# Similarities of batch b+2 made among the down products of batch b, and the attention steps around them reordered

### Which function is being tuned?

```
def xattn(h, adj_raw):                      # h = ctx, adj_raw = layernorm(x)
    Q = (h @ Wq.T) split in 4 heads; K = (h @ Wk.T) split in 4 heads
    sim = einsum('bhnd,bhmd->bnm', Q, K) / (sqrt(32) * 4)
    threshold = top_k(sim, int(512 * 0.3))[0][:, :, -1:]
    A = sigmoid(sim) * (sim >= threshold)
    A = (A + swapaxes(A, -1, -2)) * 0.5
    gamma = sigmoid(gamma_raw)
    return (1 - gamma) * adj_raw + gamma * A

def ffn(z):                                 # z = layernorm(x)
    scores = softmax(z @ gate_w.T); w, idx = top_k(scores, 2); w = w / sum(w)
    routed = sum over the two experts of w * ((silu(z @ w1[e]) * (z @ w3[e])) @ w2[e])
    shared = silu(z @ sw1) * (z @ sw3) @ sw2
    return routed + shared

x = x + xattn(ctx, layernorm(x))
x = x + ffn(layernorm(x))
```

### What was edited?

- PE stream: the similarities of batch 1 are made before the rows of batch 0 are transposed, those of batch b+2 after the first down step of batch b; the context of batch b+2 is transposed before the sixth up step and its query product made after it. The transposes of the masked matrix stand before the first down step instead of inside the second. The rows z are transposed tile by tile instead of column block by column block.
- Halvings: 1, 2, 1, 2 at steps 0 to 3 (before 1, 2, 2, 1); pick and the row statistics of x at step 3, rank and mask at step 4 (before: statistics ahead of step 0, pick at 4, rank and mask at 5), join at step 6 ahead of add_y.
- Normalised rows: two tiles on GpSimd and two on ScalarE (before four on GpSimd).
- Sync queue: the store of z of batch 0 is issued before the three expert weight loads that wait for the shared weights to be split.
- The squares of expert weights: ten on ScalarE between the tanh and the normalisation of batch 0, six at steps 6 to 9 of batch 0 (before all sixteen at steps 4 to 9).
- Discarded outputs of the counts and early squares go to SBUF instead of PSUM or the slot that they shared with the late squares; the similarities of batch 1 use banks 4 to 7, the others 0 to 3 (waits and buffers that only follow from this are cut below).

```diff
@@ -227,12 +231,15 @@
             return list(range(NT - n)), list(range(NT - n, NT))
-        AT_STEP = [1, 2, 2, 1]
+        AT_STEP = [1, 2, 1, 2]
+        PICK_STEP, MASK_STEP = len(AT_STEP) - 1, len(AT_STEP)
+        POOL_ROWS, ACT_ROWS = (0, 1), (2, 3)
         STEPS = SC + NT
-        SQUARES = [(0, s) for s in (4, 5, 5, 6, 6, 6, 6, 7, 7, 7, 7, 8, 8, 8, 8, 9)]
+        EARLY_SQUARES = 10
+        SQUARES = [None] * EARLY_SQUARES + [(0, s) for s in (6, 7, 7, 8, 8, 9)]
         assert len(SQUARES) == 2 * E
...
@@ -241,6 +248,7 @@
         LOADED = [g for g in range(2 * E) if (g + 1) * KC * FI >= 2 * KC * FS] + [g for g in range(2 * E) if (g + 1) * KC * FI < 2 * KC * FS]
+        FREE_SLOTS = len([g for g in range(2 * E) if (g + 1) * KC * FI >= 2 * KC * FS])
         LOW_SHARED = 1 + 2 * SC
...
@@ -257,6 +265,9 @@
         INV_MADE = {4: range(0, 8), 5: range(8, SLOTS * TT)}
         INV_USED = {5: range(0, 8), 6: range(8, 16), 7: range(16, SLOTS * TT)}
+
+        def sim_bank(b, t):
+            return HG0 + t if b == 1 else t
         def halving_range(s):
...
@@ -289,24 +300,32 @@
             load_batch(0)
             load_batch(1)
-            sp.wait_ge(sm("w_turned"), 1)
+            sp.wait_ge(sm("w_ev"), 2)
             full = FS // P
             sp.dma_start(sw2_sb[:, 0:full, :], sw2[0:full * P].rearrange("(c p) n -> p c n", p=P)).then_inc(sm("sw2_in"), 16)
             sp.dma_start(sw2_sb[FS % P:2 * (FS % P), full, :], sw2[full * P:FS]).then_inc(sm("sw2_in"), 16)
-            for n, g in enumerate(LOADED):
+
+            def load_w13(n):
+                g = LOADED[n]
                 src = (w1, w3)[g // E][g % E]
                 if n >= 4:
                     sp.wait_ge(sm(f"w13_in{n % 4}"), 16 * (n // 4))
-                if g == 0:
-                    sp.wait_ge(sm("sw_low"), LOW_SHARED)
                 sp.dma_start(w13_in[:, g + 1], src.rearrange("(k p) i -> p k i", p=P)).then_inc(sm(f"w13_in{n % 4}"), 16)
+
+            for n in range(FREE_SLOTS):
+                load_w13(n)
             for b in range(B):
-                sp.wait_ge(sm("z_done"), NT * (b + 1))
+                sp.wait_ge(sm("z_done"), len(POOL_ROWS) * (b + 1))
+                sp.wait_ge(sm("z_done_act"), len(ACT_ROWS) * (b + 1))
                 sp.dma_start(z_dram[b * N:(b + 1) * N].rearrange("(t p) n -> p t n", p=P), z).then_inc(sm("z_out"), 16)
                 if b >= 1:
                     store_res(sp, b - 1)
                     if b + 1 < B:
                         load_batch(b + 1)
+                else:
+                    sp.wait_ge(sm("sw_low"), LOW_SHARED)
+                    for n in range(FREE_SLOTS, 2 * E):
+                        load_w13(n)
             fullf = FI // P
...
@@ -439,29 +458,38 @@
                 link(gp.tensor_scalar(sc2[:, 0, :], mv2[:, :, 1], LN_EPS, None, ALU.add))
                 link(gp.tensor_tensor(sc2[:, 1, :], sc2[:, 0, :], mhalf[:], ALU.pow))
                 link(gp.tensor_tensor(sc2[:, 0, :], sc2[:, 1, :], mv2[:, :, 0], ALU.mult))
-                link(gp.tensor_scalar(sc2[:, 2, :], sc2[:, 0, :], -1.0, None, ALU.mult))
-                for t in range(NT):
+                gp.tensor_scalar(sc2[:, 2, :], sc2[:, 0, :], -1.0, None, ALU.mult).then_inc(sm("norm_set"), 1)
+                gp.wait_ge(sm("norm_set"), b + 1)
+                for t in POOL_ROWS:
                     gp.tensor_scalar(z[:, t, :], x1[b % 2][:, t, :], sc2[:, 1, t:t + 1], sc2[:, 2, t:t + 1],
                                      ALU.mult, ALU.add).then_inc(sm("z_done"), 1)
-            for b in range(B + 1):
-                if b == 2:
+            def low_experts(b, at):
+                for g in split_at(b, at):
+                    if on_pool(b, at):
+                        low_expert(g)
+
+            standard(0)
+            blend(0)
+            norm(0)
+            put_entries(0)
+            sigmoid(0)
+            add_a(0)
+            normed(0)
+            standard(1)
+            for b in range(B):
+                if b == 1:
                     norm(1)
-                if b < B:
-                    standard(b)
-                    if b == 0:
-                        norm(0)
-                    blend(b)
-                for step_at in range(STEPS):
-                    if b:
-                        for g in split_at(b - 1, step_at):
-                            if on_pool(b - 1, step_at):
-                                low_expert(g)
-                    if b < B and step_at == SC - 1:
-                        put_entries(b)
-                        sigmoid(b)
-                        add_a(b)
-                        normed(b)
+                if b + 1 < B:
+                    put_entries(b + 1)
+                    blend(b + 1)
+                    sigmoid(b + 1)
+                    add_a(b + 1)
+                    normed(b + 1)
+                if b + 2 < B:
+                    standard(b + 2)
+                for at in range(STEPS):
+                    low_experts(b, at)
             gp.wait_ge(sm("z_out"), 16 * B)
...
@@ -514,19 +542,31 @@
         @block.scalar
         def _(act):
             act.dma_start(c_in, ctxt[0].rearrange("(t p) d -> p t d", p=P)).then_inc(sm("ctx_in0"), 16)
-            act.wait_ge(sm("gamma_in"), 16)
-            act.activation(gam[:, 1:2], gam[:, 0:1], ACT.Tanh, scale=0.5).then_inc(sm("gamma_tanh"), 1)
-            act.wait_ge(sm("w_psum"), 1)
-            act.copy(qk[:], bank(0)[:, 0:DC]).then_inc(sm("w_ev"), 1)
-            act.copy(gwT[:], ps[:, 1, 0:KC * E].rearrange("p (k e) -> p k e", e=E)).then_inc(sm("w_ev"), 1)
-
-            def project(b):
+
+            def keep_weights():
+                act.wait_ge(sm("w_psum"), 1)
+                act.copy(qk[:], bank(0)[:, 0:DC]).then_inc(sm("w_ev"), 1)
+                act.copy(gwT[:], ps[:, 1, 0:KC * E].rearrange("p (k e) -> p k e", e=E)).then_inc(sm("w_ev"), 1)
+
+            def keep_ctx(b):
                 act.wait_ge(sm("ctx_turned"), b + 1)
                 if b:
                     act.wait_ge(sm("sim_made"), NT * b)
-                act.copy(cT, bank(HG0)).then_inc(sm("cT_done"), 1)
+                act.copy(cT, bank(PROJ)).then_inc(sm("cT_done"), 1)
+
+            def keep_query(b):
                 act.wait_ge(sm("q_made"), b + 1)
-                act.copy(qT, bank(HG0 + 1)).then_inc(sm("q_done"), 1)
+                act.copy(qT, bank(PROJ)).then_inc(sm("q_done"), 1)
+
+            def tanh_gamma():
+                act.wait_ge(sm("gamma_in"), 16)
+                act.activation(gam[:, 1:2], gam[:, 0:1], ACT.Tanh, scale=0.5).then_inc(sm("gamma_tanh"), 1)
+
+            def normed(b):
+                act.wait_ge(sm("norm_set"), b + 1)
+                for t in ACT_ROWS:
+                    act.activation(z[:, t, :], x1[b % 2][:, t, :], ACT.Identity, scale=sc2[:, 1, t:t + 1],
+                                   bias=sc2[:, 2, t:t + 1]).then_inc(sm("z_done_act"), 1)
             def keep_sims(b):
                 for t in range(NT):
...
@@ -587,11 +627,11 @@
             def square_expert(n):
                 g = LOADED[n]
                 act.wait_ge(sm(f"w13_in{n % 4}"), 16 * (n // 4 + 1))
+                if n == EARLY_SQUARES:
+                    act.wait_ge(sm("sw_low"), LOW_SHARED)
                 if n:
                     act.wait_ge(sm("squared"), n)
-                else:
-                    act.wait_ge(sm("sw_low"), LOW_SHARED)
-                act.activation(w13_in[:, 0], w13_in[:, g + 1], ACT.Square, accum_out=wsq[:, g:g + 1]).then_inc(sm("squared"), 1)
+                act.activation(square_junk if n < EARLY_SQUARES else w13_in[:, 0], w13_in[:, g + 1], ACT.Square, accum_out=wsq[:, g:g + 1]).then_inc(sm("squared"), 1)
             def high_shared():
                 act.wait_ge(sm("scaled"), 1)
@@ -621,30 +661,43 @@
                     act.wait_ge(sm("hg_done"), g)
                 act.activation(silu_part[P - m:P], bank(HG0 + 2 * (c % 2))[0:m], ACT.Silu, scale=scl[0:m, 0, 1:2]).then_inc(sm("silu_done"), 1)
-            project(0)
+            keep_ctx(0)
+            keep_weights()
+            keep_query(0)
+            tanh_gamma()
             keep_sims(0)
             act.wait_ge(sm("enough_set"), 1)
             for i in range(HALVINGS):
                 count(0, i)
+            keep_ctx(1)
             high_shared()
+            keep_query(1)
             tanh(0)
+            for n in range(EARLY_SQUARES):
+                square_expert(n)
+            normed(0)
             turn_z(0)
+            keep_sims(1)
             for b in range(B):
-                if b + 1 < B:
-                    project(b + 1)
-                else:
+                if b == B - 1:
                     act.wait_ge(sm("lg_shifted"), 1)
                     act.activation(rt[:, 1, :], rt[:, 0, :], ACT.Exp).then_inc(sm("lg_exp"), 1)
                 for s in range(SC + NT):
                     if s < SC:
+                        if s == SC - 1 and b + 2 < B:
```

(146 more changed lines are left out.)

### Where does the old version spend its time?

The page is one execution under the profiler, slowest core; times in us unless marked ns, Lnnn a source line. Parts: engine busy times, 40 slices in busy tenths (PEclk is TensorE's granted clock), DMA queues, the critical chain, the costliest instruction groups (busy, mean ns, idle before and its releaser), DMA issues.

```text
span 659.0 us, 9428 instructions
## 1 busy us (share of the span) xinstructions
PE 562.4 (85%) x2707; PEld 308.8 (47%) x2708; DVE 336.8 (51%) x748; ACT 228.6 (35%) x470; POOL 263.2 (40%) x370
## 2 busy tenths in 40 slices
PE   6602896697997999799969899999999999999990
PEld 2601542243443444334435456656656566566550
DVE  1787683945588677975996322222322323223220
ACT  1770293592742356234631121211212212112110
POOL 2277230740536451651531334444434444444332
PEclk9855899797996999888969999999999999999996
DMA  8980005022000310023050544443443434435333
GB/s 299 373 330 0 1 16 196 0 97 96 16 1 1 131 61 1 0 90 127 1 175 1 156 125 80 70 86 67 79 81 66 81 76 70 90 64 80 65 39 41
DMA packets 31115, 56.45 MB, mean 86 GB/s; under 512 B 2280, under 2 KB 12776, under 8 KB 31088
## 3 DMA queue, kind: packets, MB, share of 16 engines
q0 software_dynamic: 8736, 20.45, 17.9%
q1 hardware_dynamic: 20240, 34.62, 14.8%
q10 hardware_dynamic: 2112, 1.05, 0.5%
HBM read 37.24 MB, written 18.87 MB: 85 GB/s over the span
## 4 chain that ended last, share of the span: by engine, by line
PE 60%; DVE 18%; ACT 8%; DMA 4%; issue 3%; POOL 1%; DVEq 0%; POOLq 0%; SPq 0%; ACTq 0%
PE ps L1292 21%; PE ps L1309 14%; PE ps L1213 7%; PE ps L1224 7%; ACT w_sb L594 3%; PE ps L1236 2%; DVE junk L739 2%; PE ps L1158 2%; DVE room L818 2%; PE ps L1301 2%; DMA z_rows<-room 2%; DVE room L758 2%; DMA out<-room,ridx 1%; ACT ps L565 1%; DVE top L776 1%
## 5 line engine op out<-in xcount | busy, mean ns | idle before, releaser
L1292 PE MATMUL ps<-w_sb,room 128*128 x936 | 146.0, 312 | 2.7 <-DVE room L1027 2.7
L1292 PEld LDWEIGHTS ps<-w_sb,room 128*128 128x128 f16 x936 | 91.2, 98 | 68.8 <-issue 24.6
L1213 PE MATMUL ps<-arena 128*128 128x512 f16 x528 | 116.9, 383 | 0.3 <-DVE wnorm L843 0.3
L1309 PE MATMUL ps<-arena,room 128*128 (+1 forms) x234 | 106.8, 593 | 0.0
L1224 PE MATMUL ps<-sw_sb,arena 128*128 128x512 f32 x192 | 98.8, 661 | 9.2 <-DVE arena L890 9.2
L658 ACT ACTIVATE room<-ps,scl 128x352 f32<-128x352 f32 x39 | 21.6, 555 | 212.4 <-PE ps L1292 212.4
L1110 DVE SCALAR_TENSOR_TENSOR room<-ps,scl,room 128x352 f32<-128x352 f32 x39 | 22.8, 584 | 132.4 <-ACT room L658 132.4
L493 POOL DMA_INDIRECT out<-room,ridx x39 | 62.5, 1602 | 62.4 <-DVE room L1119 60.8
L1213 PEld LDWEIGHTS ps<-arena 128*128 128x128 f16 x528 | 51.8, 99 | 64.6 <-issue 4.0
L1224 PEld LDWEIGHTS ps<-sw_sb,arena 128*128 128x128 f32 x192 | 37.3, 208 | 64.8 <-issue 52.4
L480 POOL DMA_INDIRECT room<-z_rows,gidx x39 | 40.9, 1047 | 59.9 <-PE ps L1236 57.3
(11 more groups left out here) (201 smaller groups left out, 740.5 us busy)
## 6 DMA issues: line engine op xcount, KB each, us to landing
w_sb<-in_L_ffn_w SPq DMA_DIRECT2D x16, 704.0 KB, 7.2
arena<-in_x SPq DMA_DIRECT2D x4, 1024.0 KB, 8.7
z_rows<-room SPq DMA_DIRECT2D x4, 1024.0 KB, 4.5
out<-arena SPq DMA_DIRECT2D x4, 1024.0 KB, 5.0
arena<-in_L_ffn_w SPq DMA_DIRECT2D x8, 512.0 KB, 4.9
w_sb<-in_L_ffn_sw SPq DMA_DIRECT2D x2, 1408.0 KB, 8.7
arena<-in_L_ffn_w SPq DMA_DIRECT2D x8, 192.0 KB, 5.3
sw_sb<-in_L_ffn_sw SPq DMA_DIRECT2D x1, 1280.0 KB, 16.2
```

What stands on the lines that cost most here:

```text
L1213: ins = pe.matmul(bank(HG0 + 2 * (c % 2) + a), w, zT[b % 2][:, hz, k, :], start=(k == 0 and hw == hz), stop=(k == KC - 1 and hw == 1))
L1292: ins = pe.matmul(bank(EH + 2 * par + a)[:, 0:FI], zgT[par][:, hz, k, :], w13_v[:, bass.ds(e + E * a, 1), k, hw, :].rearrange("p a i -> p ...
L1309: ins = pe.matmul(bank(EY + par), hgT[par][0:m, c, :], w2_v[0:m, bass.ds(e, 1), c, :].rearrange("p a n -> p (a n)"), start=(c == 0), stop= ...
```

### What were the times without the change?

| what | before |
|---|---|
| median of 3 runs | 659.68 us |
| the profiled execution's own time | 660.73 us |
| its span in the profile | 659.0 us, mean granted clock 0.92 |
| TensorE, VectorE, ScalarE, GpSimd busy | 562.4, 336.8, 228.6, 263.2 us |
| first up product of batch 0, 1, 2, 3 starts at | 77.25, 160.5, 231.85, 298.2 us |
| TensorE busy in 77.4 to 160.4, 160.4 to 232.0, 232.0 to 298.2 us | 66.1, 66.3, 60.8 us |

### What happened to the run time?

Run time went up by 1.9%.

| | before | after |
|---|---|---|
| median | 659.32 us (4 runs) | 671.35 us (4 runs, 670.4 to 673.07) |
| ratio to before | | 1.0188, 95% interval 1.016 to 1.0216 |
| span, mean granted clock | 659.0 us, 0.92 | 668.7 us, 0.916 |
| first up product of batch 0, 1, 2, 3 | 77.25, 160.30, 231.85, 298.05 | 70.23, 150.07, 231.64, 309.67 |
| length of batches 0, 1, 2 | 83.05, 71.55, 66.20 | 79.84, 81.57, 78.03 |

The kernel became 1.9% slower. Three of the four runs before took 658.8 to 659.7 us; the fourth, a slow one at 911 us, is left out of the ratio. The starts of the batches are read from TensorE's timeline and lie up to 0.2 us before those in the table ahead of the prediction. Batch 0 starts 7.0 us earlier and is 3.2 us shorter, batches 1 and 2 are 10.0 and 11.8 us longer, the rest is 1.9 us shorter: 9.7 us in the spans of the two profiled executions, where the medians are 12.0 us apart.

What follows compares the result with a forecast made beforehand. TensorE was taken to bound the shared products of batches 0 to 2 while it is given work. Sum: 659.7 us, plus 26 for batches 1 and 2, minus 5 for batch 0, gives 681 us, range 667 to 694.

Steps and rivals of the forecast that it cites:

- slower by over 2%: Whole kernel: the outcome in which the change costs more than 2% of the time; chance 0.78.
- batch 0, put at 5 us ahead: Batch 0 with its start: gains from earlier start, mask and squares, less moved down products and colder clock; about 5 us.
- Main cause: Batches on TensorE: transposes ahead of all down products leave it idle until the mask; 10 us lost in batches 1, 2 each.
- The mask comes no sooner: Each batch: halvings stay tied to up steps and row statistics precede ranking, so the mask comes some 47 us in.
- Batches 1 and 2, forecast 26 us longer together: Batches 1 and 2: lost filling of the wait plus a later mask, about 13 us each.
- The later mask: Batches 1 and 2: the mask itself arrives 2 to 3 us later.
- The earlier start: Before batch 0's first up product: similarities of batch 1 leave the path and normalisation is halved; 5 to 6 us gained.
- The earlier mask: Batch 0: picking no longer waits for the row store to land behind weight loads; 7 us gained.
- The moved down products: Batch 0: down products now behind the mask, together with a colder clock, cost 10 to 13 us.
- the end of the batch: End of batch 0: making squares of expert weights early gains about 4 us.
- The strongest way to the other side: Batches: halving fed from the start delivers the mask near the up products' end, nothing is lost; about 645 us.

### Why was the prediction right, and which terms were mis-sized?

The prediction said 681 us, slower, because the transposes of the masked matrix now stand in TensorE's order ahead of all down products. The kernel took 671.35 us: right in direction and mechanism, 10 us too pessimistic. The loss is little more than half of the 21 us forecast: 1.9%, with an interval of 1.6 to 2.2, where "slower by over 2%" had been given a chance of 0.78. The term that was sized worst is batch 0, put at 5 us ahead and measured at 10.2.

**Main cause.** TensorE executes in order, and the mask of the next batch is ready some 16 us after the up products end. Before, 22 of the 48 records of the down products (10.0 us) ran in that wait; after, all 48 follow the mask and TensorE stands for 11.5 to 13.5 us in each of batches 0 to 2. Putting the transposes first in the kernel before, and nothing else, took it from 660.88 to 682.83 us (one run, 15 us above the slowest of the 19 beside it). The changed kernel is 11.5 us faster than that, which is what the rest of the change gives back. The Trainium skill (PSUM — Partial Sum Buffer, Engine vs sequencer instructions) says that matmuls start and complete in program order; the traces agree: in batch 2 the first down record starts at 279.46 us, 0.9 us after the last transposes began, although its inputs for the first five chunks were ready 12 us before, at 267.1.

**The mask comes no sooner.** Right. It was forecast at 47 us into each batch; the last transposes start after 47.7, 47.5 and 46.9 us. The six halvings remain tied to the up steps, and the row statistics behind picking are on the path. The path runs differently from what was argued: through GpSimd, whose blend (5.8 us from first to last instruction) waits for the statistics and holds the sigmoid. With statistics and blend early in the changed kernel the last transposes of batch 2 began after 44.6 us, as before the change, and the kernel still took 666.35 us, 5.0 less. A late mask is the smaller part.

**Batches 1 and 2, forecast 26 us longer together.** They are 21.8 us longer. The down records after the mask cost 9.1 and 8.5 us more, not 10, because the slow start behind a wait had been paid before as well: in batch 2 the last 26 records took 15.68 us, 0.60 each, against 0.45 in the first 22, and after the change all 48 take 24.22, 0.50 each. The later mask cost 1.0 and 2.4 us, not 2 to 3. In batch 2 the wait ahead of the gate grew by another 1.0 us, which the forecast did not have.

**Batch 0, forecast 5 us ahead with its start.** It is 10.2 us ahead, and this is the largest miss of a single term. The earlier start gave 7.0 us, not 5 to 6. The earlier mask gave 6.7 us, as forecast (7). The forecast named only the store's landing, 11.6 us after its issue; the store had also been issued 36.6 us after its rows were ready, because a load ahead of it in the queue was itself waiting. The moved down products cost 9.9 us, below the 10 to 13 that were written down for them and a colder clock; and the end of the batch, where ScalarE's squares had held the row copies, gave 6.4 us instead of 4. There the wait of 4.9 us went, the context transposes and the query product (2.7 us) moved ahead of the mask into time in which TensorE waits anyway, which the forecast did not count, and the similarities took 3.7 us instead of 5.1; a new wait of 2.9 us ahead of the gate stands against it. Two of the gains were measured in the kernel before: the early store alone takes it from 661.21 to 652.21 us, with ten early squares as well it takes 648.48.

**From batch 3 on** the forecast had nothing; it measured 1.9 us less. Its first 48 up records took 10.5 us instead of 12.2.

**What the prediction did not see.** The transposes are not the only lock. Two more came with the same change: the query product waits for a copy that ScalarE makes behind the tanh (TensorE idle 10.7 and 10.8 us in batches 0 and 1 under that name), and on VectorE the sixth hidden chunk, which every down product needs in the end, is made behind the mask. With the transposes put back inside the second down step, and the next similarities moved one step later to make room, the changed kernel became slower still (685.82 us); with ranking, tanh and mask also one step later it took 665.52. So inside the changed kernel the place of the transposes is not by itself what keeps the wait empty. Why the last of these did not come lower is read from its trace: 5.2 us for the fifth hidden chunk behind the statistics, 7.7 us before the gate behind the weight splits, and 9.0 us in batch 1 for similarities that the experiment itself had moved late. About 648 us had been expected of it. Whether the changed kernel comes to that with the statistics and the similarities back in their places as well was not tried.

**The strongest way to the other side**, the mask ready near the end of the up products, did not come up: in batch 2 halving ended 27.8 us into the batch, 2.5 us before the up products did, and 19 us of picking, statistics, ranking and masking were left.

### What carries over to other kernels?

Before moving a consumer of late data forward in an in-order engine, ask what it now stands in front of: work that needs nothing from it belongs ahead of it, as long as enough stays behind to hide what the late data sets off. Ask the same of every engine that feeds the stretch, since steps moved on three engines gave three locks here, and undoing one of them made the kernel slower, not faster. A store that frees a buffer goes into its queue ahead of loads that must themselves wait and that nobody needs yet: here that alone was worth 1.5%.

### What did the runs show of the hardware?

- Idle time of TensorE can cost again behind it. Before the change the first 22 down records of batch 2 followed the up products without a gap: granted clock 1.00 (2.4 GHz), 0.455 us a record. After the change the 48 records behind the idle 12.57 us ran at a mean granted clock of 0.91, part of them at the lower level of 1.2 GHz, and took 24.2 us, where 48 at the rate of those 22 would take 21.8. In batch 0 after the change the idle 10.68 us were followed by the query product (2.08 us, elsewhere 1.02) and the transposes, and the 48 records behind those ran at 1.00 in 22.1 us: the cost falls on whatever comes first. The Trainium skill (TensorE: Matmul & The Clock Gate, Part 1: The HAM clock gate) says that the throttled clock is the default and activity releases it; these rows agree.
- Short waits ahead of the gate do not always cost. Behind waits of 2.87 us the up products of batch 2 after the change ran at 0.94 and took 30.3 us (before, behind shorter waits, 1.00 and 28.65), while those of batch 3 ran at 1.00, 10.5 us for the first 48. In the kernel before, a wait of 1.89 us there was followed by 0.86 and 12.2 us; with only the transposes moved first the same wait was followed by 1.00 and 10.5. So the 1.9 us gained from batch 3 on lie mostly in the clock, and no run here shows what decided it.
- ScalarE's counts write their discarded result to SBUF since the change, to PSUM before: 712 ns each instead of 681 (48 of each). The Trainium skill (PSUM — Partial Sum Buffer, Specifications (TRN2)) says that ScalarE writes faster to PSUM than to SBUF, and the two numbers agree with it. The destination was not changed by itself, but the two values are the same in every run of either kind that was read.
